# Routing marks and positions of three batches moved from VectorE to GpSimd, ranks one unit later

## The chip, the cores and the metric

The kernel runs on one core of one Trainium2 chip. The metric is the device time of one execution in microseconds, as the median of several runs. Engine names: TensorE (PE in the profile, PEld its weight loads), VectorE (DVE), ScalarE (ACT), GpSimd (POOL), SyncE (SP, which here issues most transfers; SPq is its queue).

## The reference

One transformer layer with adaptive layer norms on x of shape (4, 512, 128), float32. Attention has 16 heads of width 8, with values equal to keys; the feed-forward part is a mixture of 8 experts of width 512, of which each token uses the best two.

```
mod = (silu(c) @ wmod).reshape(4, 6, 1, 128)          # sa, ca, ga, sb, cb, gb
ga, gb = sign(g) * max(|g|, 0.25)
h = layernorm(x) * (1 + ca) + sa
k = v = h @ Wk ; q = h @ Wq                            # 16 heads
x = x + ga * (softmax(q k^T * 128**-0.5) v @ Wo + bo)
h = layernorm(x) * (1 + cb) + sb
logits = h @ router_w.T                                # 8 experts
values, indices = top_k(logits, 2) ; weights = softmax(values)
y_e = gelu(h @ w1_e.T + b1_e) @ w2_e.T + b2_e          # exact gelu
x = x + gb * (weights[0] * y_indices[0] + weights[1] * y_indices[1])
```

## The kernel before

**Attention.** The work of the four batches is cut into 16 groups G of four heads (four groups g = 0 to 3 per batch b), and each group into eight units s. In unit (G, s) TensorE makes two scores of group G (score, L1387), the maxima's products of one unit of group G + 2 (maxima, L1376) and one step of the weighted sum (weigh, L1403). VectorE reduces the maxima (max_unit, L1031), ScalarE takes two exponentials (exp, L855). In between lie per-group steps: at s = 3 the turn of the next group's maxima (turn_max, "m", L1410), which needs GpSimd's max_split (L624 to L627) and is copied by ScalarE to mrow (L807); at s = 4 the turn of the previous group's output (turn_out, "o", L1417), which VectorE normalises (L1038, L1040). ScalarE copies the output accumulator at s = 2 (o_copy, L813).

**A finished batch.** While batch b is in attention, batch b - 1 goes through its output projection, second norm and routing, in steps placed by the table BEHIND: "aT" at (0, 6), "y" at (0, 7), "h2T" at (1, 7), "lg" at (2, 0) and "px" at (2, 2), as (g, s). "lg" is the logits' matmul (route); VectorE then runs choose(): a copy of the logits, the best two of 8 values for each of 4 token tiles, the difference of the two best (L1073, released as top_r), which ScalarE's exponential in its own queue waits for; then the marks: indices as floats (L1074), hot = index equals expert (L1076), hots = the sum of the two marks in bf16 (L1081, hot_r). "px" is rank() on TensorE, which counts the marks before each token with triangular and ones matrices (L1458 to L1463). VectorE then runs place(): the running count (L1088), slots = rank + start (L1089, releases the bank as px_r), and the positions: hot times slots (L1092), a sum over experts (L1094), a cast (L1097, pos_r).

**GpSimd.** Its program for each G is in order: max_split(G + 1), v_group(G + 1) (L594, waits for weigh), then what the step has: norm2 at g = 1, number and the first four scatters of the batch's rows at g = 2 (enter, L694, into slots_scr), the last four and the weights' softmax at g = 3.

**Banks.** All of TensorE's small outputs and the scores share a ring of three banks, in the order in which TensorE writes them (list ring, function take). An item waits until the item three places ahead of it has been read.

**The last batch** (d = 3) has its routing among the expert blocks, by the table LAST and last_batch(), all on VectorE.

**Expert blocks.** 39 blocks of 128 rows follow the attention. SyncE loads their rows from slots_scr (load_rows, L448) once the scatters of the first three batches have landed (L434, L435); the second part of them after the last batch's. For each block TensorE turns the rows (turn_block, L1499), expands (L1508), contracts (L1520); ScalarE takes the gelu; VectorE adds the bias, GpSimd scatters the result (L701).

Of the kernel before, what the change touches and what calls it, by code (L numbers as in the profile page):

```python
# [37 lines left out]
P = 128  # L38
# [9 lines left out]
def build(nc, x, cT, wk, wqp, wkp, wo, bo, router_wT, w1b, w2T, b2, wmod, out):  # L48
    B, T, E = x.shape
# [49 lines left out]
    with ExitStack() as ctx:  # L99
# [6 lines left out]
        def sem(name):  # L106
            return ctx.enter_context(nc.semaphore(name))
# [129 lines left out]
        def gated_sum(engine, link, b, tiles, scaled=False):  # L237
# [4 lines left out]
            if not scaled:  # L242
# [41 lines left out]
        aT_ps = sem("aT_ps"); aT_r = sem("aT_r"); y_ps = sem("y_ps"); wo_r = sem("wo_r"); stat0_r = sem("stat0_r")  # L284
        x2_r = sem("x2_r"); stat2_r = sem("stat2_r"); h2_r = sem("h2_r"); h2T_ps = sem("h2T_ps")
        h2T_r = sem("h2T_r"); lg_ps = sem("lg_ps"); top_r = sem("top_r"); wexp_r = sem("wexp_r")
        hot_r = sem("hot_r"); px_ps = sem("px_ps"); pos_r = sem("pos_r"); id_r = sem("id_r"); wts_r = sem("wts_r"); scaled_r = [sem(f"scaled_r{b}") for b in range(B)]
        pad_w = sem("pad_w"); h2b_r = sem("h2b_r"); end_r = sem("end_r"); ent_w = [sem(f"ent_w{r}") for r in range(2)]
        start_r = sem("start_r"); eid_r = sem("eid_r"); bias_r = sem("bias_r"); rstd_r = sem("rstd_r")
        dest_r = sem("dest_r")  # L290
# [11 lines left out]

        AHEAD = {(-2, 2): ("xnT", 2), (-2, 4): ("q", 2), (-2, 5): ("k", 2), (-2, 6): ("v", 2),
                 (-1, 0): ("xnT", 3), (-1, 2): ("q", 3), (-1, 4): ("k", 3), (-1, 5): ("v", 3)}
        BEHIND = {(0, 6): "aT", (0, 7): "y", (1, 7): "h2T", (2, 0): "lg", (2, 2): "px"}

        def extras(G, s):

# [216 lines left out]
        def _(pool):  # L525
# [61 lines left out]
            def v_group(G):  # L587

                b, g = G // GB, G % GB
                pool.wait_ge(v_r, b + 1)  # L590
                pool.wait_ge(vpad_r, 2)
                if G >= 2:
                    pool.wait_ge(pv_done, 2 * TT * (G - 1))
                pool.tensor_copy(vcur[G % 2][:, :, :, 0:S],  # L594
                                 v_all[:, b * TT:(b + 1) * TT, HG * S * g:HG * S * (g + 1)]
                                 .rearrange("p k (h s) -> p k h s", h=HG)).then_inc(vcur_r, 1)
# [81 lines left out]
            def weights(d):  # L678
# [5 lines left out]
                link(pool.tensor_tensor(w[:, :, 1], wexp[:], w[:, :, 0], ALU.mult))  # L684
                pool.sem_inc(wts_r, 1)

            def enter(d, k):

                if k == 0:
                    pool.wait_ge(pos_r, d + 1)  # L690
                    pool.wait_ge(h2b_r, 16 * (d + 1))
                    pool.wait_ge(id_r, d + 1)
                n, t = k // TT, k % TT
                pool.indirect_dma_start(  # L694
                    slots_scr, bass.IndirectOffsetOnAxis(ap=pos[d % 2][:, k:k + 1], axis=0),
                    h2c[:, n, t, :], None).then_inc(ent_w[d % 2], 16)
# [28 lines left out]
            for G in range(-2, GROUPS):  # L725
                b, g = G // GB, G % GB
                if 0 <= G + 1 < GROUPS:
                    max_split(G + 1)
                    v_group(G + 1)
                if G == -1:  # L730
                    split(0, 1)
                if G == 0:
                    split(1, 1)
                    pool.wait_ge(row_r, 4)
                    gate(ga_row)
                if G == 1:
                    gate_wo()
                    bias_x(0)
                if G == 2:
                    gate(gb_row)  # L740
                    shift_cb()
                if G == 3:
                    split(0, 2)
                    bias_x(1)
                if G == 4:
                    split(1, 2)
                    split(0, 3)
                if G == 7:
                    bias_x(2)
                if G == 8:  # L750
                    split(1, 3)
                    bias_x(3)
                if g == 1 and b >= 1:
                    norm2(b - 1)
                if g == 2 and b >= 1:
                    number(b - 1)
                    for k in range(TT):
                        enter(b - 1, k)
                if g == 3 and b >= 1:
                    for k in range(TT, 2 * TT):  # L760
                        enter(b - 1, k)
                    weights(b - 1)
# [163 lines left out]
        def _(dve):  # L926
# [129 lines left out]
            def choose(d):  # L1056
                dve.wait_ge(lg_ps, d + 1)
                dve.wait_ge(consts, 12)
                link(dve.tensor_copy(logits[:], bank("lg", d)[:, 0:TT * NX].rearrange("p (t e) -> p t e", e=NX)))
                dve.sem_inc(lg_r, 1)  # L1060
                for t in range(TT):
                    ins = dve.max(top[:, t, :], logits[:, t, :])
                    link(ins, 1) if t == TT - 1 else ins.then_inc(dchain, 1)
                    if t < TT - 1:
                        chain[0] += 1
                for t in range(TT):
                    ins = dve.max_index(topi[:, t, :], top[:, t, :], logits[:, t, :])
                    link(ins, 1) if t == TT - 1 else ins.then_inc(dchain, 1)
                    if t < TT - 1:
                        chain[0] += 1  # L1070
                if d:
                    dve.wait_ge(wts_r, d)
                dve.tensor_tensor(wexp[:], top[:, :, 1], top[:, :, 0], ALU.subtract).then_inc(top_r, 1)  # L1073
                link(dve.tensor_copy(topf[:], topi[:, :, 0:2].rearrange("p t n -> p n t")))  # L1074
                shape = (P, 2 * TT, NX)
                link(dve.tensor_tensor(hot[:].rearrange("p n t e -> p (n t) e"),  # L1076
                                       iota_e[:].rearrange("p (o e) -> p o e", o=1).broadcast_to(shape),
                                       topf[:].rearrange("p n (t o) -> p (n t) o", o=1).broadcast_to(shape), ALU.is_equal))
                if d:
                    dve.wait_ge(px_ps, d)  # L1080
                dve.tensor_tensor(hots[:], hot[:, 0], hot[:, 1], ALU.add).then_inc(hot_r, 1)  # L1081

            def place(d):


                dve.wait_ge(px_ps, d + 1)
                got = bank("px", d)
                link(dve.tensor_tensor(run[:, d + 1, :], got[:, TT * NX:(TT + 1) * NX], run[:, d, :], ALU.add))  # L1088
                link(dve.tensor_tensor(slots[:], got[:, 0:TT * NX].rearrange("p (t e) -> p t e", e=NX),  # L1089
                                       run[:, d:d + 1, :].broadcast_to((P, TT, NX)), ALU.add))  # L1090
                dve.sem_inc(px_r, 1)
                link(dve.tensor_tensor(hslots[:].rearrange("p (n t) e -> p n (t e)", n=2), hot[:].rearrange("p n t e -> p n (t e)"),  # L1092
                                       slots[:].rearrange("p (o t) e -> p o (t e)", o=1).broadcast_to((P, 2, TT * NX)), ALU.mult))
                link(dve.tensor_reduce(posf[:].rearrange("p n t -> p (n t)"), hslots[:], AX_X, ALU.add))  # L1094
                if d >= 2:
                    dve.wait_ge(ent_w[d % 2], 16 * 2 * TT * (d // 2))
                dve.tensor_copy(pos[d % 2][:], posf[:].rearrange("p n t -> p (n t)")).then_inc(pos_r, 1)  # L1097
# [483 lines left out]
```

## Time and profile before

| what | value |
|---|---|
| median of 3 runs | 319.44 us (316.08 to 321.74) |
| the profiled execution | 317.63 us |
| its span | 315.6 us |
| TensorE busy | 281.1 us (89%) |
| VectorE busy | 250.6 us (79%) |
| ScalarE busy | 222.7 us (71%) |
| GpSimd busy | 188.5 us (60%) |
| attention | from about 41 to 221 us |
| expert blocks | from about 222 to 302 us |

The span is what the profiler saw of the program; the execution's own time is some 2 us longer. Busy shares are averages over stages with different limits; the chain of work that ended last, and the waits ahead of single instructions, say which engine was the last one in a given stretch. TensorE's ends are modelled. TensorE's granted clock was 1.00 in all stretches used here.

### The profile page before, as it was taken

To read this page: it belongs to the slowest core of one execution; us is meant where nothing else is said; L and a number is where in the kernel's file an instruction comes from. 1 tells how busy PE (TensorE), PEld (TensorE's weight loads), DVE (VectorE), ACT (ScalarE), POOL (GpSimd) and SP (SyncE) were. 2 spreads that over 40 slices of the span, in tenths; PEclk is the share of its full clock that TensorE was granted. 3 is DMA by queue.
4 is the path that set the end of the run, shared out by engine and by line. 5 is a ranking of instruction groups with operands and counts; after the bars stand their busy time and mean duration, and the time that the engine had idled before them with its cause. 6 is when DMAs were issued, how large, how long until landed. Compare 5 with 4: busy or idle time off the path is not lost.

```text
span 315.6 us, 7691 instructions
## 1 busy us (share of the span) xinstructions
PE 281.1 (89%) x2534; PEld 150.0 (48%) x2534; DVE 250.6 (79%) x543; ACT 222.7 (71%) x529; POOL 188.5 (60%) x291
## 2 busy tenths in 40 slices
PE   6988899999998989998999998998899999999910
PEld 2742322222242322242322232433799999999910
DVE  5899899999989899989899989561576855655684
ACT  1323368999977878977878977898456777666751
POOL 7798479677697255867156317273046777864570
PEclk9999989999999999999999999999999999999975
DMA  6123243211422212625433422163401544311606
GB/s 184 53 58 93 92 142 122 77 29 53 139 84 84 83 32 60 183 75 164 136 101 82 125 69 64 40 165 136 99 30 42 128 115 115 93 50 32 214 0 199
DMA packets 31254, 30.31 MB, mean 96 GB/s; under 512 B 5743, under 2 KB 24019, under 8 KB 31216
## 3 DMA queue, kind: packets, MB, share of 16 engines
q1 hardware_dynamic: 27768, 24.80, 27.2%
q0 software_dynamic: 2848, 4.52, 4.6%
q10 hardware_dynamic: 600, 0.52, 0.6%
q8 instruction: 20, 0.33, 0.4%
q14 instruction: 18, 0.15, 0.2%
HBM read 16.69 MB, written 11.82 MB: 90 GB/s over the span
## 4 chain that ended last, share of the span: by engine, by line
PE 61%; DVE 17%; ACT 7%; issue 5%; SPq 5%; DMA 4%; POOL 0%; DVEq 0%; POOLq 0%
PE pv L1403 17%; PE mxp L1520 10%; PE mxp L1508 10%; PE ring L1387 9%; DVE mcol L1031 8%; PE mxp L1376 5%; SPq L363 5%; ACT probs L855 5%; PE ring L1417 3%; ACT o_sb L813 2%; PE ring L1432 1%; PE ring L1499 1%; PE ring L1447 1%; DMA qs<-parts_q 1%; DMA x_all<-in_x 1%
## 5 line engine op out<-in xcount | busy, mean ns | idle before, releaser
L855 ACT ACTIVATE probs<-ring 128x512 f32<-128x512 f32 x256 | 139.0, 599 | 23.1 <-PE ring L1387 20.6
L1031 DVE TENSOR_REDUCE mcol<-mxp 128x2 f32<-128x1024 f32 x128 | 148.7, 1219 | 7.8 <-PE mxp L1376 7.0
L1403 PE MATMUL pv<-probs,vcur 128*32 128x256 f32 x1024 | 82.1, 394 | 5.0 <-ACT o_sb L813 4.2
L1387 PE MATMUL ring<-qs,ks 51*128 51x512 bf16 x256 | 77.8, 385 | 1.0 <-DVE attn L1040 0.9
L1376 PE MATMUL mxp<-ks,qs 48*128 48x512 bf16 x256 | 71.8, 385 | 7.4 <-DVE mcol L1031 5.8
L701 POOL DMA_INDIRECT y_scr<-probs,dest x39 | 41.6, 1065 | 23.5 <-DVE dest L1192 13.1
L1403 PEld LDWEIGHTS pv<-probs,vcur 128*32 128x32 f32 x1024 | 20.8, 108 | 55.6 <-issue 36.8
L884 ACT ACTIVATE g_sb<-mxp,w_blk 128x128 f32<-128x128 f32 x156 | 44.7, 376 | 2.3 <-PE mxp L1508 2.3
L694 POOL DMA_INDIRECT slots_scr<-h2c,pos x32 | 31.8, 994 | 17.7 <-DVE pos L1097 7.8
L1508 PE MATMUL mxp<-xbT,w_blk 128*128 128x128 f32 x312 | 41.4, 276 | 0.4 <-ACT xbT L892 0.4
L1508 PEld LDWEIGHTS mxp<-xbT,w_blk 128*128 128x128 f32 x312 | 38.0, 192 | 0.6 <-ACT xbT L892 0.6
L1387 PEld LDWEIGHTS ring<-qs,ks 51*128 51x128 bf16 x256 | 17.1, 94 | 41.2 <-ACT probs L855 23.5
L1208 DVE TENSOR_TENSOR probs<-mxp,b_row 128x128 f32<-128x128 f32 x39 | 11.3, 291 | 19.9 <-PE mxp L1520 19.4
L892 ACT COPY xbT<-ring 128x128 f32<-128x128 f32 x39 | 10.4, 266 | 23.7 <-PE ring L1499 23.7
L1202 DVE COPY w_blk<-w_all 128x1028 f32 (+1 forms) x39 | 22.9, 589 | 1.9 <-issue 1.5
L1520 PE MATMUL mxp<-w_blk,g_sb 128*128 128x128 f32 x176 | 23.3, 276 | 0.3 <-ACT g_sb L884 0.3
L1520 PEld LDWEIGHTS mxp<-w_blk,g_sb 128*128 128x128 f32 x176 | 21.4, 192 | 0.5 <-ACT g_sb L884 0.5
L1376 PEld LDWEIGHTS mxp<-ks,qs 48*128 48x128 bf16 x256 | 13.5, 94 | 16.6 <-DVE mcol L1031 13.6
L594 POOL COPY vcur<-v_all 128x128 f32<-128x128 f32 x16 | 4.6, 289 | 24.7 <-PE pv L1403 24.7
L1520 PE MATMUL mxp<-w_all,g_sb 128*128 x136 | 18.0, 275 | 0.0
L624 POOL CAST mneg<-mcol 128x16 bf16<-128x16 f32 x16 | 3.1, 196 | 23.5 <-DVE mcol L1031 22.9
L1520 PEld LDWEIGHTS mxp<-w_all,g_sb 128*128 128x128 f32 x136 | 16.6, 192 | 0.0
(207 smaller groups left out, 342.4 us busy)
## 6 DMA issues: line engine op xcount, KB each, us to landing
ks<-k_scr SPq DMA_DIRECT2D x28, 96.0 KB, 2.2
qs<-q_scr SPq DMA_DIRECT2D x28, 96.0 KB, 2.3
v_all<-slots_scr SPq DMA_DIRECT2D x39, 64.5 KB, 2.0
q_scr<-parts_q SPq DMA_DIRECT2D x18, 128.0 KB
k_scr<-parts_k SPq DMA_DIRECT2D x18, 128.0 KB
w_all<-in_w1b SPq DMA_DIRECT2D x8, 258.0 KB
w_all<-in_w2T SPq DMA_DIRECT2D x8, 256.0 KB
probs<-y_scr SPq DMA_DIRECT2D x8, 256.0 KB, 3.4
```

The costliest lines, as they stand in the source:

```text
L363: engine.dma_start(to[row:row + S], parts[n][at:at + S * PAIRS, part[slot], :]).then_inc(done, 16)
L694: pool.indirect_dma_start(slots_scr, bass.IndirectOffsetOnAxis(ap=pos[d % 2][:, k:k + 1], axis=0), h2c[:, n, t, :], None).then_inc(ent_w[d ...
L701: pool.indirect_dma_start(y_scr, bass.IndirectOffsetOnAxis(ap=dest[:, i:i + 1], axis=0), yb[i % XR], None, bounds_check=2 * TOK - 1, oob_i ...
L855: act.activation(probs[:, kt, j, :], bank("sc", NS * G + n)[:], ACT.Exp, scale=EXP_SCALE).then_inc(p_ready, 1)
L884: last = act.activation(g_sb[i % 2][:, P * f:P * (f + 1)], hp[i % 2][:, P * f:P * (f + 1)], ACT.Gelu, bias=w_blk[i % WR][:, FF + f:FF + f ...
L1031: dve.tensor_reduce(mcol[G % 2][:, :, u], mxp[u % 2][:], AX_X, ALU.max, negate=True).then_inc(mx_used, 1)
L1202: dve.tensor_copy(w_blk[i % WR][:, 0:n], w_all[:, bass.ds(expert[i] * WX, n)]).then_inc(w1_r, 1)
L1376: last = pe.matmul(mxp[u % 2][:, a, :], qs[g][rows, pr, P * qt:P * (qt + 1)], ks[g][rows, pr, :], start=True, stop=True)
L1387: pe.matmul(bank("sc", NS * G + n)[:], ks[g][rows, pr, P * kt:P * (kt + 1)], qs[g][rows, pr, :], start=True, stop=True).then_inc(sc_ready, 1)
L1403: last = pe.matmul(pv[32 * j:32 * (j + 1), cols], vcur[G % 2][:, kt, j, :], probs[:, kt, j, cols], start=kt == 0 and c == 0, stop=kt == TT ...
L1508: last = pe.matmul(hp[i % 2][:, P * f:P * (f + 1)], w_blk[i % WR][:, P * f:P * (f + 1)], xbT[i % 2][:], start=True, stop=True)
L1520: last = pe.matmul(y, g_sb[i % 2][:, P * f:P * (f + 1)], w2, start=f == 0, stop=f == FC - 1)
```

## The change

For the first three batches (d < B - 1) choose() on VectorE returns after the difference of the two best, and place() after the slots (with a new semaphore, slots_r). GpSimd gets two new functions: mark(d), between max_split and v_group at g = 2, makes topf, hot and hots; it subtracts the indices from the expert numbers and then compares with zero, where VectorE compares the two tensors directly. positions(d), between number and the first four scatters, makes hot times slots, sums the eight experts in three halvings in place and casts into pos. The ranks ("px") move from unit (2, 2) to (2, 3), for TensorE and VectorE alike, where they stand behind the turn of the maxima. In the ring of banks they trade places accordingly. The last batch keeps its steps on VectorE.

```diff
-        BEHIND = {(0, 6): "aT", (0, 7): "y", (1, 7): "h2T", (2, 0): "lg", (2, 2): "px"}
+        BEHIND = {(0, 6): "aT", (0, 7): "y", (1, 7): "h2T", (2, 0): "lg", (2, 3): "px"}
...
+            def mark(d):
+                pool.wait_ge(top_r, d + 1)
+                pool.wait_ge(consts, 12)
+                link(pool.tensor_copy(topf[:], topi[:, :, 0:2].rearrange("p t n -> p n t")))
+                shape = (P, 2 * TT, NX)
+                link(pool.tensor_tensor(hot[:].rearrange("p n t e -> p (n t) e"),
+                                        iota_e[:].rearrange("p (o e) -> p o e", o=1).broadcast_to(shape),
+                                        topf[:].rearrange("p n (t o) -> p (n t) o", o=1).broadcast_to(shape), ALU.subtract))
+                link(pool.tensor_scalar(hot[:], hot[:], 0.0, 1.0, ALU.is_equal, ALU.mult))
+                if d:
+                    pool.wait_ge(px_ps, d)
+                pool.tensor_tensor(hots[:], hot[:, 0], hot[:, 1], ALU.add).then_inc(hot_r, 1)
+
+            def positions(d):
+                pool.wait_ge(slots_r, d + 1)
+                link(pool.tensor_tensor(hslots[:].rearrange("p (n t) e -> p n (t e)", n=2), hot[:].rearrange("p n t e -> p n (t e)"),
+                                        slots[:].rearrange("p (o t) e -> p o (t e)", o=1).broadcast_to((P, 2, TT * NX)), ALU.mult))
+                n = NX // 2
+                while n > 0:
+                    link(pool.tensor_tensor(hslots[:, :, 0:n], hslots[:, :, 0:n], hslots[:, :, n:2 * n], ALU.add))
+                    n //= 2
+                if d >= 2:
+                    pool.wait_ge(ent_w[d % 2], 16 * 2 * TT * (d // 2))
+                pool.tensor_copy(pos[d % 2][:], hslots[:, :, 0]).then_inc(pos_r, 1)
...
                     max_split(G + 1)
+                    if g == 2 and b >= 1:
+                        mark(b - 1)
                     v_group(G + 1)
...
                     number(b - 1)
+                    positions(b - 1)
                     for k in range(TT):
                         enter(b - 1, k)
...
                 dve.tensor_tensor(wexp[:], top[:, :, 1], top[:, :, 0], ALU.subtract).then_inc(top_r, 1)
+                if d < B - 1:
+                    return
...
                 dve.sem_inc(px_r, 1)
+                if d < B - 1:
+                    dve.sem_inc(slots_r, 1)
+                    return
```

## Rows read from the trace of the kernel before

**Rows 1.** The page's chain that ended last, shares of the span by engine.
```profile
PE 61%; DVE 17%; ACT 7%; issue 5%; SPq 5%; DMA 4%; POOL 0%; DVEq 0%; POOLq 0%
```
**Rows 2.** The chain in order of time, group 1: start, us, what.
```profile
59.42 0.32 PE ring L1387
...
60.53 0.32 PE ring L1387
```
**Rows 3.** The chain in order of time, batch 0's routing and after (groups 6, 7).
```profile
107.47 0.20 DVE logits L1059
...
108.90 0.17 DVE wexp L1073
...
109.64 2.27 DVE mcol L1031 x2
...
112.35 0.24 DVE hslots L1092
...
113.04 2.26 DVE mcol L1031 x2
...
115.50 0.30 DVE attn L1040
...
123.17 0.17 PE ring L1410
...
124.44 0.59 PE ring L1417 x4
```
**Rows 4.** TensorE's timeline in groups 6 and 7: start, us, [idle before <-releaser].
```profile
109.74 0.18 PE L1458 MATMUL ring<-hots,before 128*128 128x32 bf16 x1
...
110.01 0.39 PE L1387 MATMUL ring<-qs,ks 51*128 51x512 bf16 x1
110.83 0.39 PE L1376 MATMUL mxp<-ks,qs 48*128 48x512 bf16 x2 [0.43 <-DVE mcol L1031]
...
112.31 0.24 PE L1410 MATMUL ring<-identb,mneg 128*48 128x128 bf16 x1 [0.31 <-DVEq L1091]
...
115.84 0.39 PE L1387 MATMUL ring<-qs,ks 51*128 51x512 bf16 x1 [0.45 <-DVE attn L1040]
...
123.10 0.24 PE L1410 MATMUL ring<-identb,mneg 128*48 128x128 bf16 x1
```
**Rows 5.** GpSimd's casts in max_split: ns min/median/max, first and last start, forms.
```profile
L624 POOL CAST mneg<-mcol x16: 196/196/197, 31.2 to 198.7; 128x16 bf16<-128x16 f32 x16
```
**Rows 6.** Groups of GpSimd's instructions by shape: busy us, mean ns | idle before.
```profile
L632 POOL TENSOR_SCALAR gsign<-mod_row 128x512 f32<-128x512 f32 x2 | 3.9, 1948 | 0.2 <-POOL parts_k L615 0.2
...
L670 POOL TENSOR_TENSOR h2c<-xn,mod_row 128x512 f32<-128x512 f32 x3 | 3.8, 1273 | 0.2
...
L625 POOL TENSOR_TENSOR mres<-mcol,mneg 128x16 f32<-128x16 f32 x16 | 3.5, 218 | 1.3
...
L633 POOL TENSOR_SCALAR gsign<-gsign 128x512 f32<-128x512 f32 x2 | 1.2, 616 | 0.2
```
**Rows 7.** GpSimd's timeline, batch 0: first scatter, next group's split of the maxima.
```profile
113.34 1.16 POOL L694 DMA_INDIRECT slots_scr<-h2c,pos  x1 [3.08 <-DVE pos L1097]
...
119.25 0.20 POOL L624 CAST mneg<-mcol 128x16 bf16<-128x16 f32 x1 [0.94 <-DVE mcol L1031]
```
**Rows 8.** TensorE's timeline from group 14 to the last batch's turn of attention.
```profile
204.29 0.24 PE L1410 MATMUL ring<-identb,mneg 128*48 128x128 bf16 x1
...
221.79 0.27 PE L1499 MATMUL ring<-ident,v_all 128*128 128x128 f32 x1
222.72 0.63 PE L1424 MATMUL ring<-ident,attn 128*128 128x128 f32 x4 [0.66 <-DVE attn L1040]
```
**Rows 9.** GpSimd's timeline, batch 2: first and last of its eight scatters.
```profile
204.46 1.12 POOL L694 DMA_INDIRECT slots_scr<-h2c,pos  x1 [1.63 <-DVE pos L1097]
...
213.45 0.96 POOL L694 DMA_INDIRECT slots_scr<-h2c,pos  x1 [0.30 <-issue]
```
**Rows 10.** SyncE: the wait for the scatters (ns, starts), first loads, landing times.
```profile
L435 SPq EVENT_SEMAPHORE  x2: 28/2970/5912, 210.9 to 252.8; - x2
...
218.16 0.88 SPq L448 DMA_DIRECT2D v_all<-slots_scr  x2
...
DMA to landing us min/median/max: 1.8/2.3/3.0
```

More of the change, by code:

```diff
@@ L286, in build @@
         h2T_r = sem("h2T_r"); lg_ps = sem("lg_ps"); top_r = sem("top_r"); wexp_r = sem("wexp_r")
-        hot_r = sem("hot_r"); px_ps = sem("px_ps"); pos_r = sem("pos_r"); id_r = sem("id_r"); wts_r = sem("wts_r"); scaled_r = [sem(f"scaled_r{b}") for b in range(B)]
+        slots_r = sem("slots_r"); hot_r = sem("hot_r"); px_ps = sem("px_ps"); pos_r = sem("pos_r"); id_r = sem("id_r"); wts_r = sem("wts_r"); scaled_r = [sem(f"scaled_r{b}") for b in range(B)]
         pad_w = sem("pad_w"); h2b_r = sem("h2b_r"); end_r = sem("end_r"); ent_w = [sem(f"ent_w{r}") for r in range(2)]
```

## The prediction

> **What bounds the kernel now.** I read the page's chain first: most of the span is TensorE, a sixth is VectorE [rows 1]. A share over the whole span says nothing about one stretch, so next I walked the chain in order of time. Ordinary attention is a TensorE rhythm: one unit (two scores, two maxima, eight weighings) every 1.11 us [rows 2], while VectorE reduces one unit's maxima every 1.13 to 1.14 us (2.27 for two, [rows 3]), so the two are nearly level and any extra work on VectorE shows. The routing steps of a finished batch are such extra work. In the stretch where batch 0 is routed the chain stays on VectorE from 107.47 to 115.80 us, 8.3 us without a break: the logits' copy, top two and marks, two reductions, the ranks, two reductions, then a normalisation [rows 3]. In the same stretch TensorE's own rows carry three waits that name VectorE: 0.43 us ahead of a maximum, 0.31 ahead of a turn of the maxima, 0.45 ahead of a score [rows 4]. So here VectorE time is wall time, as long as TensorE's own work is shorter. Batch 1's routing, in group 10, shows the same three waits once more. Batch 2's falls in group 14, where no maxima are left to reduce: there VectorE idles and ScalarE's exponentials set the pace, so taking work off VectorE there is worth nothing by itself.
>
> **The part on VectorE that goes.** In choose() three operations and their completion waits: from the end of the exponent's input, 109.07, to the next reduction, 109.64, 0.57 us. In place() three more: from the point where the slots are released (just ahead of hslots at 112.35; I put it at 112.24) to the next reduction at 113.04, 0.80 us. One increment of about 0.02 us is added. That is 1.35 us per batch, 4.0 us over three batches: the most that the change can be worth, 1.3% [rows 3].
>
> **What batches 0 and 1 get of it.** I walk both engines again on the clock of batch 0. VectorE: 109.07, three reductions (3.40) since the ranks now come after unit 3, 112.47; the kept half of place() 0.35, 112.82; one reduction, 113.96; normalisation 0.50, 114.46. Before it ended at 115.80 [rows 3]: 1.34 earlier. TensorE: the maximum of unit 3 waits for the reduction of unit 1, now 109.07 + 1.13 and 0.05 of hand-over, 110.25 instead of 110.83, so 0.57 earlier. The rest of that unit ends at 111.36, the turn of the maxima (0.17) at 111.53, then the rank matmuls, which took 0.27 of TensorE's time (109.74 to 110.01), 111.80; unit 4, 112.91; the turn of the output 0.59, 113.50; unit 5, 114.61 [rows 2 to 4]. The score of unit 6 thus starts at 114.6, with VectorE's 114.46 just behind it, against 115.84 before: 1.23 us. ScalarE, whose queue is still held until the same 109.07, may take back 0.1 to 0.15 of that at its copy of the output. I take 1.15 us, times two: 2.3 us. So TensorE takes over as the last one, and 0.2 us per batch of VectorE's saving is lost in its slack. The turn of the maxima also no longer waits for the ranks' bank; in exchange the output's turn does, and by the walk the ranks are read at 112.82, 0.1 us ahead of it.
>
> **The marks on GpSimd.** No row shows these operations on GpSimd. Four instructions: a cast of 8 elements, bounded by the 196 ns cast of 16 [rows 5]; a two-input operation of 64, between 218 ns for 16 and 1273 ns for 512 [rows 6], on that line 0.32 us; a comparison with a multiply of 64, between 0.3 (a multiply-add of 512 takes 0.62) and 1.95 (the comparison of 512) [rows 6]; I take 0.45, because by its size it lies close to the small end; an add of 32, 0.25. With three gaps of 0.07 that is 1.4 us, bounds 1.2 and 3.0. It starts at 109.1 and ends at 110.6; the rank matmuls are reached at 111.5. So a cover of 0.9 us hides it: this is what the later unit buys. Queued behind it on GpSimd are the copy of the next group's values and the token numbers, both needed many microseconds later.
>
> **The positions on GpSimd.** Five instructions: one of 64 (0.32), halvings of 32, 16 and 8 (0.25, 0.22, 0.20), a cast (0.20), four gaps of 0.07: 1.5 us, bounds 1.2 (all at the 0.2 floor) and 2.7 (twice the two-input price) [rows 5, 6]. Positions are then ready at 112.85 + 0.1 + 1.5 = 114.4, against 113.04 before, and the first scatter starts at 114.7 instead of 113.34 [rows 7]. Queued behind the four scatters is the split of the next maxima, which began at 119.25 and waited 0.94 us for VectorE [rows 7]. It would begin at 119.7 and end at 120.8, and its reader on TensorE, at 123.10 before [rows 4], comes at about 121.95. Cover: 1.15 us. Nothing to pay in batches 0 and 1.
>
> The Trainium skill ("Perfetto Trace Analysis", section "Optimizing Scalar/DVE Operations") warns that GpSimd and VectorE share an SBUF read port, so that moving work between the two might not help. By that rule the moved work would come back as longer reductions or longer GpSimd operations. The GpSimd casts that run among the reductions took 196 to 197 ns in all sixteen cases [rows 5], so the trace gives no sign of it; I keep it as a rival below.
>
> **What batch 2 pays.** Nothing is won on VectorE, and two things are moved. First, on TensorE: the turn of group 15's maxima is at 204.29 [rows 8], the rank matmuls now follow it, 0.27 us right ahead of unit 4, where before they stood in a stretch in which ScalarE was late anyhow. Also the second score of unit 4 now takes the bank that the turn of the maxima used and that ScalarE has to copy out first, behind two exponentials; before, it took an earlier score's. Together 0.3 us on the chain (bounds 0 and 0.5). Second, the scatters: rank matmuls from 204.5 to 204.8, VectorE's half 0.45 with hand-overs, 205.3, positions 1.5, first scatter at 207.1 instead of 204.46, 2.7 us late. There are eight back to back, 1.28 us apart, the last at 213.45 [rows 9]. After them SyncE, waiting since 210.9 for 5.9 us, went on at 216.8 (2.4 after the end of the last), read the first slots' addresses, and issued the first block's load at 218.16; loads landed 1.8 to 3.0 us later, median 2.3 [rows 10]. So the first block's rows came at about 220.2 (218.16 plus 2.0), and TensorE took them at 221.79: cover 1.6 us. 2.7 late they come at 222.9. The turn of the block stands ahead of the turn of the last batch's attention (222.72 before, [rows 8]; 223.0 with the 0.3 above), needs 0.3 us, and so pushes that to about 223.4. That costs a further 0.4 us, bounds 0 (landing at 1.8) and 1.4 (landing at 3.0). From there on the last batch's steps are unchanged.
>
> **Sum.** 2 x (-1.15) + 0.3 + 0.4 = -1.6 us. The profiled execution took 317.63 us, 315.6 of it span, so 316.0. The median of the three runs is 319.44, 1.8 above the profiled one; the runs lie 5.7 us apart, which is more than the whole effect. I forecast 319.44 - 1.6 = 317.8.
>
> **Rivals.**
> A, the full gain: the scatters' delay stays within its cover and TensorE follows VectorE all the way, 2 x 1.34, nothing in batch 2: -2.7, that is 316.7. For it, the cover of 1.6 us is uncertain by more than the miss. Against it, the walk of TensorE ends behind VectorE's.
> B, the saving is given back: the freed VectorE time is only exchanged for another wait in the same unit (ScalarE's 109.07, the bank of the ranks, or the shared port of the skill's rule, lengthening each of the reductions that run beside GpSimd's nine operations). It would show as 0 in batches 0 and 1 and as +0.7 in batch 2: 320.1. This is also the case in which the change does not do what it is meant to. Against it speaks that three waits name VectorE in that stretch [rows 4] and TensorE's own sum is 1.2 us less than the time passed.
> C, slower than before: GpSimd's small operations cost what the comparison row allows. Marks at 3.0 us end at 112.1, 0.6 past the rank matmuls' place, so batches 0 and 1 win only 0.55 each; in batch 2 the marks end at 204.9, 0.4 late, positions at 2.7 us are 1.2 later, and the first block's load another 1.6 us later, all of it uncovered: -1.1 + 0.5 + 0.7 + 1.6 = +1.7, 321.1. It decides from an extra scatter delay in batch 2 of about 1.5 us beyond my 2.7; below that the net is still a gain. For it: no row has these forms. Against it: every 4 to 16 element row but the power takes 0.2 to 0.33.
>
> **From cases to numbers.** Forecast 0.62, A 0.12, B 0.14, C 0.12. The cases that I keep reach from 316.7 to 320.1, and the forecast's own bounds lie inside; only C, 0.12, is left out. Runs of one kernel lay 5.7 us apart, so a median moves by a microsecond by itself, and I widen the lower end by 1.3 and the upper by 0.3: 315.4 to 320.4. A measurement of this kernel tells about 2%, 6.4 us, from no change. The greatest gain is 4.0 us by the first sum and C costs 1.7, so both outer chances are what I may have overlooked: faster 0.03, within 2% 0.93, slower 0.04.
>
> **What the profile after would show.** Right: the chain in batch 0's routing leaves VectorE after the output's turn, and the wait of a score for the normalisation (0.45) is gone; the turn of the output of group 5 to that of group 6 keeps its distance; the marks take 1.2 to 1.6 us and the rank matmuls don't wait for them; positions 1.3 to 1.8 us; the end of attention comes about 2 us earlier (last turn of the output near 219.3); in batch 2 the first scatter starts some 2.7 us later against TensorE's turn of the maxima than the 0.2 now, and TensorE waits up to half a microsecond for the first block. Wrong: TensorE waiting for GpSimd at the ranks, or at the turn of the maxima of groups 8 and 12; reductions more than 1.16 us apart; the first block's wait over 1.5 us. The blocks after about 232 us should keep their pace; a change there is nothing that I count.

## The result, and the profile after

| | before | after |
|---|---|---|
| median | 317.81 us (21 runs, 315.60 to 321.74) | 314.86 us (21 runs, 313.25 to 318.70) |
| profiled execution | 317.63 us, span 315.6 | 314.45 us, span 312.7 |
| VectorE busy | 250.6 us | 248.1 us |
| GpSimd busy | 188.5 us | 194.2 us |

The ratio is 0.9913, 95% interval 0.9891 to 0.9935: 2.8 us faster, between 2.1 and 3.5. Forecast were 1.6 us less and 317.8 us. The median of before has moved as well, from 319.44 over three runs to 317.81 over 21, so 1.6 us of the distance between 317.8 and 314.86 is the base, and about 1.3 us is an effect larger than forecast.

Landmarks that every trace has split the span: the start of the logits' copy on VectorE for batches 0, 2 and 3, and the end of VectorE's last bias addition (the last block's output).

| stretch, us | before | after | difference |
|---|---|---|---|
| start to batch 0's logits | 107.47 | 107.18 | -0.29 |
| to batch 2's logits (two routings) | 92.82 | 90.71 | -2.11 |
| to batch 3's logits (third routing, first blocks) | 34.23 | 34.57 | +0.34 |
| to the last block's output | 67.58 | 67.59 | 0.01 |
| to the end (tail) | 13.50 | 12.65 | -0.85 |

The first line is chance (the same stretch took 106.1 to 110.6 us over the fourteen profiles of this study). The second and third are where the change was argued to act. The last is where the forecast had nothing.

Batch 0's routing in the chain of the kernel after (start, us, what) answers to [rows 3]:

```profile
107.18 0.20 DVE logits L1091
...
108.61 0.17 DVE wexp L1105
108.78 3.40 DVE mcol L1063 x3
...
112.28 0.20 DVE slots L1123
```

VectorE makes three reductions in a row behind the exponent's input. TensorE's timeline of the same stretch, to be held against [rows 4]:

```profile
109.97 0.39 PE L1413 MATMUL mxp<-ks,qs 48*128 48x512 bf16 x2 [0.29 <-DVE mcol L1063]
...
111.18 0.24 PE L1447 MATMUL ring<-identb,mneg 128*48 128x128 bf16 x1
111.35 0.19 PE L1495 MATMUL ring<-hots,before 128*128 128x32 bf16 x1
...
112.74 0.66 PE L1454 MATMUL ring<-ident,o_sb 128*128 128x128 f32 x4
...
114.50 0.39 PE L1424 MATMUL ring<-qs,ks 51*128 51x512 bf16 x1
...
121.19 0.64 PE L1440 MATMUL pv<-probs,vcur 128*32 128x256 f32 x8 [0.41 <-POOL vcur L594]
```

Of the three waits on VectorE one is left, 0.29 instead of 0.43; those of 0.31 and 0.45 are gone. The score of unit 6 starts 7.32 us behind the logits' copy, 8.37 before: 1.05 us. GpSimd in the same stretch:

```profile
108.84 0.19 POOL L692 CAST topf<-topi 128x8 f32<-128x8 uint32 x1 [2.42 <-DVE wexp L1105]
109.12 0.29 POOL L694 TENSOR_TENSOR hot<-iota_e,topf 128x64 f32<-128x64 f32 x1
109.50 0.45 POOL L697 TENSOR_SCALAR hot<-hot 128x64 f32<-128x64 f32 x1
110.04 0.25 POOL L700 TENSOR_TENSOR hots<-hot 128x32 bf16<-128x32 f32 x1
...
112.72 0.32 POOL L706 TENSOR_TENSOR hslots<-hot,slots 128x64 f32<-128x64 f32 x1 [2.06 <-DVEq L1127]
113.12 0.83 POOL L710 TENSOR_TENSOR hslots<-hslots 128x32 f32<-128x32 f32 x3
114.01 0.19 POOL L714 CAST pos<-hslots 128x8 uint32<-128x8 f32 x1
114.93 1.16 POOL L723 DMA_INDIRECT slots_scr<-h2c,pos  x1 [0.72 <-POOL pos L714]
```

The marks take 1.45 us and end at 110.29, 1.06 us ahead of the rank matmuls; the positions take 1.48 us. The scatter then begins 0.73 us behind the positions, where it began 0.30 us behind VectorE's.

The wait "<-POOL vcur L594" in TensorE's last row above is a name to distrust. That matmul waits for several semaphores, and by the code it needs a copy of values made a whole group earlier. The same 0.41 us stood there before and named ScalarE's output copy; GpSimd's copy now merely ends at the same moment. The chain of the page inherits the name, and so shows 5% for GpSimd where the time belongs to the other engines; what follows reads single waits and landmarks instead.

### The profile page after: what moved, and what is told of

It reads as the page before. It is cut to its first block, busy times and chain, and to the rows that moved or that the text cites. A ratio compares the mean times of both kernels' runs of the same rounds, so it can differ in the third digit from the quotient of the medians.

```text
span 312.7 us, 7706 instructions
## 1 busy us (share of the span) xinstructions
PE 280.7 (90%) x2534; PEld 150.3 (48%) x2534; DVE 248.1 (79%) x525; ACT 222.5 (71%) x529; POOL 194.2 (62%) x318
## 4 chain that ended last, share of the span: by engine, by line
PE 61%; DVE 13%; POOL 5%; issue 5%; SPq 5%; ACT 4%; DMA 4%; DVEq 0%; POOLq 0%; ACTq 0%
PE pv L1440 15%; PE mxp L1557 10%; PE mxp L1545 10%; PE ring L1424 8%; DVE mcol L1063 7%; PE mxp L1413 5%; SPq L363 5%; POOL slots_scr L723 3%; ACT probs L887 3%; PE ring L1454 2%; PE mxp L1335 2%; PE ring L1469 1%; PE ring L1536 1%; PE ring L1484 1%; DMA qs<-parts_q 1%
## 5 line engine op out<-in xcount | busy, mean ns | idle before, releaser
L730 POOL DMA_INDIRECT y_scr<-probs,dest x39 | 39.7, 1018 | 24.1 <-DVE dest L1229 14.1
L594 POOL COPY vcur<-v_all 128x128 f32<-128x128 f32 x16 | 4.6, 289 | 12.7 <-PE pv L1440 12.7
```

The source lines that it names most:

```text
L730: pool.indirect_dma_start(y_scr, bass.IndirectOffsetOnAxis(ap=dest[:, i:i + 1], axis=0), yb[i % XR], None, bounds_check=2 * TOK - 1, oob_i ...
```

## The experiments

All landmarks in one table, in us; "start" is up to batch 0's logits, "two routings" from there to batch 2's, "third" to batch 3's, "blocks" to the last output. The ratio is to the kernel before, beside which each ran.

| kernel | start | two routings | third | blocks | tail | ratio, 95% interval |
|---|---|---|---|---|---|---|
| before | 107.47 | 92.82 | 34.23 | 67.58 | 13.50 | 1 |
| after | 107.18 | 90.71 | 34.57 | 67.59 | 12.65 | 0.9913 (0.9891 to 0.9935) |
| e0 before again | 107.51 | 92.79 | 34.23 | 67.94 | 13.53 | 0.9999 (0.9964 to 1.0034) |
| e1 ranks later | 108.88 | 92.80 | 34.46 | 67.73 | 13.53 | 1.0017 (0.9983 to 1.0051) |
| e2 marks only | 109.43 | 91.66 | 34.82 | 68.10 | 13.49 | 0.9998 (0.9957 to 1.0039) |
| e3 positions only | 106.14 | 93.32 * | 34.21 | 67.66 | 13.47 | 0.9979 (0.9941 to 1.0017) |
| e4 no cover | 109.57 | 91.09 | 35.86 * | 67.58 | 12.70 | 0.9989 (0.9949 to 1.0029) |
| e5 two batches | 109.00 | 90.69 | 34.27 | 68.21 | 13.53 | 0.9924 (0.9895 to 0.9954) |
| e6 third only | 110.56 | 92.80 | 37.06 * | 67.58 | 13.50 | 1.0006 (0.9973 to 1.0040) |
| e7 idle instructions | 108.09 | 92.81 | 34.22 | 67.59 | 13.49 | 0.9968 (0.9937 to 0.9999) |
| e8 before, sum later | 108.13 | 92.81 | 34.24 | 67.59 | 12.63 | 0.9970 (0.9940 to 1.0000) |
| e9 after, count restored | 110.52 | 90.70 | 34.55 | 67.67 | 13.56 | 0.9964 (0.9929 to 0.9999) |
| e10 two batches, sum later | 107.52 | 90.71 | 34.28 | 68.09 | 12.70 | 0.9886 (0.9849 to 0.9923) |
| e11 after again | 107.34 | 90.72 | 34.56 | 67.58 | 12.70 | 0.9927 (0.9894 to 0.9961) |

* TensorE's granted clock fell in this stretch: in e3 it was 0.79 over 142 to 150 us, in e4 0.79 over 200 to 208, in e6 0.80 and 0.77 over 203 to 219, and 1.00 there in the others. These three cells are not used.

Apart from the starred cells a stretch of the same work repeats within 0.1 us (the blocks only within 0.6, see the end), so a profile tells 0.1 us where a ratio over twelve runs tells 1 us. The profiled execution of e6, 323.25 us, was the longest of its twelve. e10 has six runs, the others twelve.

**e0, before again.** No edit.

> The kernel before once more, for its profile and as a measure of chance. The profile after shows 2.05 us less up to the last block's output and 0.85 us less behind it, where one scatter of the last block took 1.96 us in the profile before and 0.97 in the one after. Theory 'chance': the 1.96 us is not a property of the kernel before; this profile's time from the last block's output to the end is 0.5 us or more shorter than the 13.8 us before, or scatters of 1 us stand there. Theory 'kept': the 1.96 us stands there again, and the tail is as long as before within 0.2 us. Ratio 1.000 within 0.003 by both.

The tail was 13.53 us, and the 1.96 us scatter stood there again. "Chance" falls in its first trial: the long scatter belongs to the kernel.

**e1, ranks later.**

```diff
-        BEHIND = {..., (2, 0): "lg", (2, 2): "px"}
+        BEHIND = {..., (2, 0): "lg", (2, 3): "px"}
```

> Ranks at unit 3 alone, marks and positions stay on VectorE. Theory 'VectorE's time': VectorE has the same work between the logits and the normalisation, so batches 0 and 1 win nothing (the score of unit 6 within 0.1 us of before, counted from the logits' copy); batch 2 pays 0.3 us for the ranks in front of unit 4. Total 0 to +0.4 us, ratio 1.000 to 1.001. Rival 'the bank': the turn of the maxima's 0.31 us wait for the ranks' bank was the cost; then each of batches 0 and 1 wins about 0.3 us here already, and the total is -0.3.

Two routings took 92.80 us: nothing won, and the third paid 0.23. The wait of the turn of the maxima for the ranks' bank is gone, and yet nothing is gained, since TensorE's timeline (of e1) has the time again in the two neighbouring waits, 0.86 for 0.43 and 0.58 for 0.45 [rows 4]:

```profile
112.24 0.39 PE L1415 MATMUL mxp<-ks,qs 48*128 48x512 bf16 x2 [0.86 <-DVE mcol L1065]
117.25 0.39 PE L1426 MATMUL ring<-qs,ks 51*128 51x512 bf16 x1 [0.58 <-DVE attn L1074]
```

"The bank" falls. A wait that names an engine without slack is not a cost of its own place.

**e2, marks only.** The change without positions():

```diff
-                    positions(b - 1)
...
-                if d < B - 1:
-                    dve.sem_inc(slots_r, 1)
-                    return
```

> Ranks at unit 3 and marks on GpSimd, positions stay on VectorE. Theory 'VectorE's time': the 0.57 us of the marks is won in full in batches 0 and 1, since VectorE stays the last one there; batch 2 pays 0.3 us: -0.8 us in the body, ratio 0.997. Rival 'the bank and the order': most of the 1.05 us per batch is here already, -1.8 us.

Two routings took 91.66, 1.16 less: 0.58 per batch for the 0.57 us of VectorE's marks. The wait of the score of unit 6 for the normalisation is still there (0.47), so VectorE is still the last one and gives back its saving one for one. The third stretch cost 0.59, 0.25 more than with the full change. In batch 2's routing VectorE's search for the best two started 0.70 us behind the logits' copy, where it started 0.35 behind it with the full change. VectorE's timeline of e2, then of the kernel after:

```profile
201.79 0.37 DVE L1096 MAX8 top<-logits 128x8 f32<-128x8 f32 x4 [0.51 <-DVE logits L1093]
```
```profile
198.24 0.37 DVE L1094 MAX8 top<-logits 128x8 f32<-128x8 f32 x4 [0.16 <-DVE logits L1091]
```

The marks and the exponent come later by it; why the gap is longer there is not shown.

**e3, positions only.** The change without mark(), ranks at (2, 2).

> Positions on GpSimd alone, marks on VectorE and ranks at unit 2 as before. Theory 'VectorE's time': VectorE is 0.7 us shorter, TensorE's own sum from the turn of the maxima at 112.31 on (0.17, two units, the turn of the output) lets the score of unit 6 start at 115.3, so 0.55 us is won per batch; batch 2 pays nothing on TensorE, and its scatters start some 1.6 us later, inside the cover: -1.1 us in the body, ratio 0.9965. If the scatters' delay in batch 2 does cost, the first block's rows are waited for by over 0.4 us.

The clock spoilt the stretch of batch 0 (47.51 to batch 1's logits), batch 1's took 45.81 us, 0.50 less than before's 46.31, and both turns of the output behind either routing came 0.47 to 0.49 us earlier: 0.55 was expected. The expectation put the missing part of VectorE's 0.8 us down to TensorE coming last; the trace says otherwise. VectorE's normalisation and TensorE's score of unit 6 in e3:

```profile
113.69 0.29 DVE L1076 TENSOR_TENSOR attn<-ring,rden 128x128 f32<-128x128 f32 x1
```
```profile
114.04 0.39 PE L1428 MATMUL ring<-qs,ks 51*128 51x512 bf16 x1
```

The normalisation ends 7.84 us behind the logits' copy (106.14 here), 8.32 before, so VectorE itself is 0.48 earlier, and the score stands 0.06 behind it as it stood 0.05 behind it before. All of VectorE's gain is won; it is only smaller than 0.8. Between the reduction ahead of place() and the next one lie 0.55 us instead of 1.13, and from there to the end of the normalisation 2.85 instead of 2.76. The third stretch is as before (34.21), though its first scatter started 1.2 us later: a delay inside the cover.

**e4, no cover.** The change with the ranks at (2, 2).

> The change with the ranks left at unit 2. The marks end on GpSimd 0.9 us after TensorE comes to the ranks, so TensorE waits there. Theory 'the later unit is cover': TensorE's sum from the marks' end, 110.6 on the clock before, gives 115.0 for the score of unit 6, 0.8 us won per batch instead of 1.05; batch 2, where nothing is won, pays about 0.6 us instead of 0.33: -1.0 us in the body. Rival 'the later unit is only cost': -2.1 us, better than the change itself.

Two routings took 91.09, so 1.73 us won against 2.11 with the later unit, 0.87 per batch (expected 0.8). TensorE waits at the ranks; its timeline in batch 0 of e4:

```profile
112.78 0.18 PE L1498 MATMUL ring<-hots,before 128*128 128x32 bf16 x1 [1.03 <-ACT probs L890]
```

Here, too, the name is wrong: it is GpSimd's hots, which ended at 112.68, that was waited for. This is the one kernel in which TensorE does come last. Its normalisation on VectorE and the score of unit 6 on TensorE:

```profile
116.55 0.29 DVE L1075 TENSOR_TENSOR attn<-ring,rden 128x128 f32<-128x128 f32 x1
```
```profile
117.21 0.39 PE L1427 MATMUL ring<-qs,ks 51*128 51x512 bf16 x1
```

The normalisation ends 7.27 us behind the logits' copy (109.57 here), as early as with the change, but the score starts 0.37 behind it. "The later unit is only cost" falls; as cover it is worth 0.19 us a batch. The third stretch can't be read for the clock.

**e5, two batches.**

```diff
-        BEHIND = {..., (2, 3): "px"}
+        BEHIND = {...}
+        PX_AT = (3, 3, 2)
...
-                    if g == 2 and b >= 1:
+                    if g == 2 and b - 1 in (0, 1):
                         mark(b - 1)
...
-                    positions(b - 1)
+                    if b - 1 in (0, 1):
+                        positions(b - 1)
...
-                if d < B - 1:
+                if d in (0, 1):
```

> The change for batches 0 and 1 only; batch 2 keeps marks, positions and ranks as before. Theory: batch 2's part costs 0.33 us and brings nothing, so this kernel ends its attention 2.1 to 2.4 us earlier than before (2.05 with the change), and the first block's rows are waiting again. Rival 'batch 2's part is free': 2.05 as with the change.

The two routings are as with the change (90.69), and the third costs 0.04 instead of 0.34: batch 2's part is pure cost in this stretch, 0.3 us. The tail is 13.53 us again, so by the landmarks this kernel gains 0.3 us on the one after and loses 0.9.

**e6, third only.** The change for batch 2 alone.

> The change for batch 2 only. Theory: +0.33 us up to the turn of the output of group 14, the same at the end of attention, and no wait for the first block beyond 0.4 us; ratio 1.001. Rival by my prediction on record: +0.7. Theory 'the tail belongs to the change' would show the shorter tail here too.

The clock fell by a fifth over 16 us of this stretch, so it can't be read. What stays is the tail, 13.50: moving batch 2 alone does not bring the shorter one.

**e7, idle instructions.**

```diff
                     number(b - 1)
+                    for _ in range(9):
+                        link(pool.memset(spare_p[:], 0.0))
```

> The kernel before with nine chained writes of eight elements to an unused tile on GpSimd in each of the first three batches, ahead of the first scatter, where GpSimd waits for VectorE: 27 instructions more, as in the change, and no work moved. Body unchanged within 0.1 us in batches 0 and 1. Theory 'chance' for the tail: its length from the last block's output varies as in the kernel before's own profiles. Theory 'the count of GpSimd's instructions sets the long scatter': the 1.96 us scatter is gone and the tail is 0.8 us shorter, ratio 0.997.

Body as before to 0.01 us, tail 13.49, scatter 1.97: GpSimd's count of instructions does not set it. The ratio, 0.9968 with an interval that just leaves out 1, is not borne out by any stretch of the profile. A ratio of 0.997 over twelve runs is therefore no evidence by itself, and e8 below has the same.

What then differs in the tail? The two kernels with 12.7 us (after, e4) share one thing on VectorE. The tail before, GpSimd's timeline, then VectorE's:

```profile
302.12 1.96 POOL L701 DMA_INDIRECT y_scr<-probs,dest  x1 [1.05 <-DVE probs L1208]
304.38 1.15 POOL L701 DMA_INDIRECT y_scr<-probs,dest  x1 [0.30 <-issue]
```
```profile
302.02 1.22 DVE L243 TENSOR_TENSOR probs<-probs,wts 128x1024 f32<-128x1024 f32 x1
```

and after:

```profile
300.06 0.97 POOL L730 DMA_INDIRECT y_scr<-probs,dest  x1 [1.05 <-DVE probs L1245]
301.34 0.98 POOL L730 DMA_INDIRECT y_scr<-probs,dest  x1 [0.30 <-issue]
```
```profile
300.25 1.23 DVE L243 TENSOR_TENSOR probs<-probs,wts 128x1024 f32<-128x1024 f32 x1 [0.20 <-issue]
```

Before, VectorE's weighted sum of batch 2 starts 0.10 us ahead of the second last scatter; after, a gap of 0.20 us called issue puts it 0.19 us behind. Two kernels test the two halves of that.

**e8, before, sum later.**

```diff
+            for _ in range(2):
+                link(dve.memset(tick[:], 0.0))
             gated_sum(dve, link, 2, slice(0, TT)).then_inc(fin_r[2], 1)
```

> The kernel before with two chained writes of one element on VectorE just ahead of the weighted sum of batch 2, which so starts about 0.25 us later; nothing else is changed. In eight profiles the second last scatter of a result took 1.91 to 1.98 us where that sum's first operation began within 0.1 us of it, ahead of it or with it, and 0.97 us in the two where it began 0.2 us later (VectorE's row then shows 0.20 us of 'issue'). Theory 'who comes first': this kernel's scatter takes 0.97 us and the time from the last block's output to the end is 12.7 instead of 13.5 us, ratio 0.9975. Theory 'GpSimd's own instructions': nothing changes, the scatter takes 1.96 us.

GpSimd's and VectorE's timelines of e8:

```profile
302.78 0.97 POOL L702 DMA_INDIRECT y_scr<-probs,dest  x1 [1.05 <-DVE probs L1209]
304.05 0.97 POOL L702 DMA_INDIRECT y_scr<-probs,dest  x1 [0.30 <-issue]
```
```profile
302.95 1.23 DVE L244 TENSOR_TENSOR probs<-probs,wts 128x1024 f32<-128x1024 f32 x1
```

The sum is 0.17 us behind the scatter, the scatter takes 0.97 us, the tail 12.63. Nothing else moved. So the order of these two, not anything on GpSimd, makes the 0.87 us. The ratio, 0.9970, is of the size that this would give, but e7 showed as much with no change of the tail: the profile carries this, not the runs.

**e9, after, count restored.**

```diff
                     turns()
+                    for _ in range(18):
+                        link(dve.memset(tick[:], 0.0))
```

> The kernel after with 18 writes of one element added on VectorE where it idles (behind the block lists, in group 15), so that VectorE's program is again as long as before. Body as after. Theory 'the gap comes from VectorE's instruction stream': the 0.20 us of issue ahead of the weighted sum moves elsewhere, the sum starts at once, the scatter takes 1.96 us, and the tail is 13.5 us: 0.85 us slower than after, ratio to before 0.994. Rival: tail stays 12.7 us.

GpSimd's and VectorE's timelines of e9:

```profile
303.45 1.97 POOL L731 DMA_INDIRECT y_scr<-probs,dest  x1 [1.04 <-DVE probs L1248]
305.73 1.15 POOL L731 DMA_INDIRECT y_scr<-probs,dest  x1 [0.30 <-issue]
```
```profile
303.36 1.22 DVE L244 TENSOR_TENSOR probs<-probs,wts 128x1024 f32<-128x1024 f32 x1
```

With 18 idle instructions, 90 us ahead of the tail, the gap is gone, the scatter takes 1.97 us and the tail 13.56. So the gap goes with the length of VectorE's program, which the change shortened by 18 operations: it stands in the three kernels with 525 instructions on VectorE (after, e4, e11) and in none of the eleven with 531 to 545. What makes it is not shown. The 0.85 us is won by the change, but by where it leaves a gap, not by the work that it moves.

**e10, two batches, sum later.** The edits of e5 and e8.

> The change for batches 0 and 1 only, and the weighted sum of batch 2 started 0.25 us later. Theory: 2.1 us from the body and 0.85 from the tail, 2.9 to 3.0 us in all, ratio 0.9908, the best of all; beside the kernel after, 0.2 to 0.3 us better, which the runs will hardly tell but the landmarks of the trace will.

Ratio 0.9886, 0.9849 to 0.9923, median 314.30: the lowest of all, but over six runs, with the stretches 90.71, 34.28 and a tail of 12.70. Its interval overlaps that of the change (0.9927 beside it, 0.9894 to 0.9961), and 0.5 us of its body's and tail's gain went in the blocks (68.09), so "better than after" is shown for the third stretch (0.3 us), not for the whole.

**e11, after again.** No edit.

> The kernel after once more, beside the others. Theory: from the logits of batch 0 to those of batch 2 90.7 us (92.8 before), 0.33 us more than before from there to the turn of the last but one output, tail 12.7 us, with the scatter of 0.97 us and the 0.20 us of issue again. If the tail was chance in the first profile, it is 13.5 us here.

90.72, 34.56 and 12.70: all three as in the first profile.

## Why the prediction was wrong

**Which engine bounds the routing: right.** Three waits named VectorE, and VectorE's time taken off was wall time: 0.58 us a batch for 0.57 (e2), 0.47 to 0.50 for the 0.48 that VectorE gained in e3.

**The gain in batches 0 and 1: the size near, the step behind it wrong.** Forecast 2 x 1.15, measured 2.11. The prediction walked VectorE 1.34 us earlier and TensorE 1.23, and said "So TensorE takes over as the last one". It did not. Batch 0 of five kernels, us behind the logits' copy:

| kernel | VectorE's normalisation ends | TensorE's score of unit 6 starts |
|---|---|---|
| before | 8.32 | 8.37 |
| after | 7.27 | 7.32 |
| e2 marks only | 7.74 | 7.80 |
| e3 positions only | 7.84 | 7.90 |
| e4 no cover | 7.27 | 7.64 |

VectorE, then TensorE, in the kernel after:

```profile
112.73 1.23 DVE L1063 TENSOR_REDUCE mcol<-mxp 128x2 f32<-128x1024 f32 x1 [0.26 <-DVE slots L1123]
...
114.16 0.29 DVE L1072 TENSOR_TENSOR attn<-ring,rden 128x128 f32<-128x128 f32 x1
```
```profile
113.87 0.64 PE L1440 MATMUL pv<-probs,vcur 128*32 128x256 f32 x8
114.50 0.39 PE L1424 MATMUL ring<-qs,ks 51*128 51x512 bf16 x1
```

Everywhere but in e4 the score follows the normalisation by 0.05 to 0.06 us, and VectorE's gains of 0.58 in e2 and 0.48 in e3 add up to the 1.05 of the whole within 0.01. So the 0.3 us missing from 1.35 was never won on VectorE. Two terms of its walk were too short: the part of place() that stays is 0.55 us with its waits (112.18 to 112.73), not 0.35, and the reduction and normalisation behind it take 1.72, not 1.64. TensorE was close: from its weighing to that score lie 0.63 us where 0.57 is usual, so it was ready some 0.06 ahead, and as its ends are modelled the draw may be closer still. Its own sum was right to 0.12 (ready at 7.26, forecast 7.14), with the maximum of unit 3 at 2.79 us behind the logits' copy, 110.26 on the clock of before against 110.25 forecast, and the weighing of that unit 0.4 us behind the second score, 0.1 more than in an undisturbed unit. That the forecast, taken from TensorE, came within 0.2 us for both batches is partly luck: VectorE's true walk happened to end beside it.

**The cover of the marks: right.** 1.45 us against 1.4, and 1.06 us to spare against 0.9. Without the later unit 0.19 us a batch is lost (e4). Positions 1.48 against 1.5. Rival C, long GpSimd operations, is out: the comparison took 0.45 us, the value taken.

**The shared port: not where I looked.** The Trainium skill ("GPSIMD Engine Reference", section "1. Specifications") says of GpSimd's SBUF interfaces that they are shared with VectorE, with contention where VectorE runs an instruction with two SBUF inputs or in a two-port mode. In the routing the reductions, one input from PSUM, kept their 1.13 us spacing (3.40 us for three) and GpSimd's operations their price, so rival B is out. The weighted sum in the tail, though, has two SBUF inputs, and the scatter that meets it takes 1.0 us more if it comes second. The fourteen profiles hold many shorter meetings of the kind; one in the kernel before, GpSimd's timeline and VectorE's:

```profile
299.94 1.13 POOL L701 DMA_INDIRECT y_scr<-probs,dest  x1 [1.11 <-DVE probs L1208]
```
```profile
299.80 0.43 DVE L246 TENSOR_TENSOR probs<-probs 128x256 f32<-128x256 f32 x1
```

The scatter began with 0.29 us of the operation left and took 0.16 more than 0.97. Of the scatters of results that the timelines give as single rows, 45 began while one of the operations of such a sum (128x256 to 128x1024, both inputs in SBUF) had 0.27 to 1.13 us left, and all 45 ended 0.84 to 0.86 us behind that operation's end. Another 87 began at least 0.1 us into a copy of an expert's weights (128x1028, SBUF to SBUF) with 0.2 us or more of it left, and ended 0.81 to 0.86 behind the copy's end. The 12 that began with 0.2 us or more left of a bias addition, which reads one input from PSUM, took 0.97 or 0.98. So the scatter that comes second waits for the end of the one operation, and the long sum, 1.22 us, is the dear one. That fits the rule; that the shared port is what is waited for is not shown.

**Batch 2 on TensorE: right.** Forecast 0.3, measured 0.34 (0.33 up to the turn of the output). e5 takes it away.

**Batch 2's first block: wrong, forecast +0.4, measured 0.** The delay of the scatters was even longer than forecast. GpSimd's timeline after, SyncE's wait for the scatters (ns, starts) and TensorE's timeline, for [rows 8 to 10]:

```profile
205.22 1.11 POOL L723 DMA_INDIRECT slots_scr<-h2c,pos  x1 [0.57 <-POOL pos L714]
...
214.23 0.95 POOL L723 DMA_INDIRECT slots_scr<-h2c,pos  x1 [0.30 <-issue]
```
```profile
L435 SPq EVENT_SEMAPHORE  x2: 28/3875/7722, 208.9 to 250.7; - x2
```
```profile
220.27 0.33 PE L1536 MATMUL ring<-ident,v_all 128*128 128x128 f32 x1 [0.38 <-DMA v_all<-slots_scr]
220.66 0.63 PE L1461 MATMUL ring<-ident,attn 128*128 128x128 f32 x4
```

Counted from batch 2's logits the first scatter is 3.16 us later (forecast 2.7). But SyncE was released at 216.6, 1.4 us behind the last scatter's end, not 2.4 as before: their last data landed faster. By the issue times the weights' loads (the last issued at 210.4 before, 207.8 after) lie further ahead of the last scatters now; that this is the reason is argued, not tested. TensorE did wait 0.38 us for the block, but the instruction behind it, the turn of attention, had a wait of its own: it needed the normalisation and it started 22.77 us behind the logits, 0.34 more than before, exactly what the last turn of the output was late already. I had carried over a landing time that belonged to the neighbourhood of other transfers, and added a wait without asking whether the next instruction had one of its own.

**Behind 232 us: wrong, forecast 0, measured -0.85.** This is the step that failed: "The blocks after about 232 us should keep their pace; a change there is nothing that I count". The pace was kept, the tail was not: the change left a gap of 0.20 us ahead of VectorE's weighted sum, which so started behind a scatter instead of ahead of it (e8, e9). Body and tail together: -2.11 + 0.34 - 0.85 = -2.62, and -0.29 of chance at the start gives the -2.9 between the two spans. From the forecast's -1.6 to -2.62 it is 1.0 us: 0.85 this term, 0.4 the first block's, less 0.2 by which batches 0 and 1 fell short. The range was also set around a median of three runs that 18 more moved by 1.6 us; by the base of 21 runs the same forecast is 316.2 us and the same range 313.8 to 318.8. The median of after lies 0.54 us below the stated range, so the tail's 0.85 us and the base's 1.6 were each enough to put it there. Rival A had nearly the size measured (2.7), but not the mechanism: it took its time from batches 0 and 1, where 2.11 was won.

## What to carry to other kernels

Work that leaves a bound engine is worth what that engine's next result comes earlier, and that can be less than the time of the operations that go: 1.05 of 1.35 us here, because the waits behind what stays grew. Before saying that another engine has taken over, look whether the waiting instruction still follows the first one by the same hand-over; here it did (0.05 us), although the other was only some 0.06 us away. A spare microsecond for the slower engine is bought by moving the consumer, not the producer. Move only the instances where the engine is bound: the third batch's cost 0.3 us in its own stretch and brought nothing there. And ask of every transfer or scatter near the end what starts beside it: a shift of 0.2 us in another engine's order was worth a third of the whole gain, and could be had in the kernel before with two idle instructions.

## What was not expected of the hardware

A scatter by GpSimd took 1.91 to 1.98 us in nine profiles in which a VectorE operation with two SBUF inputs of 128x1024 started 0.09 to 0.15 us ahead of it, and 0.97 in the five in which it started 0.17 to 0.19 us behind it. What it loses is the rest of the operation that it meets: it ends some 0.85 us behind that operation's end, whether 0.3 or 1.1 us were left.

VectorE showed a gap of 0.20 us called issue ahead of the weighted sum in the three kernels with 525 instructions on VectorE and in none with 531 to 545; 18 idle writes 90 us earlier took it away.

GpSimd's first scatter started 0.57 to 0.73 us behind its own chained small operations, against 0.3 behind a value from VectorE; in e7, with nine idle writes ahead of it and the same moment of release, it was 0.5 to 0.6 us later than before as well.

Left open: the blocks took 0.15 to 0.6 us longer in five profiles (e0, e1, e2, e5, e10; in e5 a wait of TensorE names a load of rows), which may be chance or not; and why VectorE's gap behind the logits' copy was 0.35 us longer in e2's batch 2.
